# A normalising and attention kernel: sums of three pairs moved, and the first maximum put inside a projection tile

### What is the reference?

```python
# layer 0
M = jnp.einsum('bhmn,bhen->bhme', K, V)
Out = jnp.einsum('bhme,bhmn->bhen', M, Q)
Out = conv1x1(Out.reshape(b, c, h, w), Wo, bo) + X      # then a batch norm
# layer 1
xn = _group_norm(xf, gamma, beta)
qkv = jnp.einsum('oc,bcl->bol', w_qkv, xn) + b_qkv[None, :, None]
q, k, v = jnp.split(qkv, 3, axis=1)                     # 8 heads of 64 channels
weight = jnp.einsum('bct,bcs->bts', q * scale, k * scale)
weight = jax.nn.softmax(weight, axis=-1)                # 1024 x 1024 for each head
a = jnp.einsum('bts,bcs->bct', weight, v)
hid = jnp.einsum('oc,bcl->bol', w_proj, a.reshape(b, c, L)) + b_proj[None, :, None]
return (xf + hid).reshape(b, c, h, w)
```

### What does the change do?

In the second layer, the sums of the pair before are moved from behind the first scores to behind the second scores, directly ahead of the first weighing, and written in a bank of the maxima's tensor in place of one of the weighing's. The query tiles go in other banks. The first of a pair's maxima is issued in the middle of the fourth projection tile, and VectorE's and ScalarE's order of work follows. The last pair of all keeps its order.

```diff
--- before.py
+++ after.py
@@ -286,7 +286,7 @@
             return mx[:, k % NH * HALF:(k % NH + 1) * HALF]
 
         def q_bank(half):
-            return psum[3 - half][:, half]
+            return psum[1 + half][:, half]
 
 
 
@@ -851,8 +851,8 @@
                                     act.wait_ge((sum_step, last_sums)[half], (LAST_SUMS, 0)[half] + max(before, 1))
                             act.activation(probs[:, i % SLOTS, :, cols], psum[half][:, :, :], ACT.Exp,
                                            scale=SCALE).then_inc(probs_ready, 1)
-                        if p and more and i == 0:
-                            copy_sums(b, p - 1, psum[2][:, 0])
+                        if p and more and i == 1:
+                            copy_sums(b, p - 1, psum[3][:, 0])
                         if not more:
                             if i == 0:
                                 for h in range(NH):
@@ -1292,10 +1292,14 @@
                     if not more:
                         end_add(pairs - 1)
                     next_qk(1)
-                    next_qk(2)
-                    if p >= 2:
-                        for h in range(NH):
-                            hid_lo(b, p - 2, h)
+
+                    def late_hid():
+                        if p >= 2:
+                            for h in range(NH):
+                                hid_lo(b, p - 2, h)
+
+                    if not more:
+                        late_hid()
                     if p == 0 and stage:
 
                         dve.wait_ge(xn_hi_done, FIRST_MADE + (b + 1) * CT)
@@ -1311,10 +1315,12 @@
                                 copied_max(m)
                             else:
                                 max_tile(m)
-                            if m == 0:
-                                next_qk(3)
-                            if p and m in (2, 4, 6, 8):
-                                invert_sums(b, p - 1, m // 2 - 1, 1)
+                            if m < 2:
+                                next_qk(2 + m)
+                            if m == 2:
+                                late_hid()
+                            if p and m in (4, 6, 8, 10):
+                                invert_sums(b, p - 1, m // 2 - 2, 1)
                         max_join(NH + (pairs + 1) * len(COPIED))
                         if p < PAIRS - 2 or not last:
                             end_add(pairs)
@@ -1547,12 +1553,14 @@
                     pe.wait_ge(work_free, n - 2)
                 return ps
 
-            def qk_tile(slot, i, before=lambda j: None):
+            def qk_tile(slot, i, before=lambda j: None, between=None):
                 of, half = QK_ORDER[i]
                 cols = slice(half * HALF, (half + 1) * HALF)
                 to = (q_bank, k_bank)[of](half)
                 for j in range(CT):
                     before(j)
+                    if between and j == CT // 2:
+                        between()
                     for k, (w, m) in enumerate(THREE):
                         last = pe.matmul(to, w_s[:, slot, of, w, j], xn[:, m, j, cols], start=(j == 0 and k == 0),
                                          stop=(j == CT - 1 and k == 2))
@@ -1589,6 +1597,9 @@
                         if more:
 
                             pe.wait_ge(k_free[0], pairs + 2)
+                    if i == 0 and half == 1 and more:
+
+                        pe.wait_ge(q_free[0], pairs + 2)
                     terms = [(k_hl[:, par, k, keys], q_hl[:, par, q, cols]) for k, q in ((HI, HI), (LO, HI), (HI, LO))]
                     if i == 0:
                         terms.append((ones_r, mx[:, cols]))
@@ -1611,7 +1622,6 @@
 
                             pe.wait_ge(k_free[1], pairs + 2)
                             pe.wait_ge(q_free[1], pairs + 2)
-                            pe.wait_ge(sums_copied, ONE + pairs)
                     for h in range(2):
                         head = slice((2 * p + h) * D, (2 * p + h + 1) * D)
                         last = pe.matmul(psum[2][h * D:(h + 1) * D, half], v_t[:, i, head],
@@ -1687,10 +1697,7 @@
                             if i == 1:
 
                                 pe.wait_ge(o_ready, ONE + pairs)
-                            if i == 2:
-
-                                pe.wait_ge(work_free, work.upto())
-                            qk_tile(p % 2, i)
+                            qk_tile(p % 2, i, between=next_max if i == QK - 1 else None)
 
                     made = [0]
 
@@ -1701,8 +1708,10 @@
                             if m == 0:
 
                                 pe.wait_ge(qk_hi_done, (pairs + 2) * QK - 1)
-                                pe.wait_ge(q_free[0], pairs + 2)
-                            if m == 1:
+                            if m == 3 and p:
+
+                                pe.wait_ge(sums_copied, ONE + pairs)
+                            if m == NT // 2:
 
                                 pe.wait_ge(qk_hi_done, (pairs + 2) * QK)
                             max_tile(1 - par, m)
@@ -1718,18 +1727,19 @@
                     next_max()
                     for i in range(NT):
                         scores(pairs, par, i, more)
-                        if p and more and i == 0:
-
-                            pe.wait_ge(k_free[1], pairs + 2)
-                            sums(pairs - 1, psum[2][:, 0])
                         if not more and i == 2:
                             sums(pairs - 1, psum[3][:, 0])
-                        next_max()
+                        if i != 1:
+                            next_max()
+                        elif p and more:
+
+                            pe.wait_ge(work_free, work.upto())
+                            sums(pairs - 1, psum[3][:, 0])
                         if i:
                             weigh(b, p, i - 1, more)
                             next_max()
                     weigh(b, p, NT - 1, more)
-                    assert made[0] == MAXES
+                    assert made[0] == MAXES or not more
                 def proj_steps(to, o, half, js):
                     cols = slice(half * HALF, (half + 1) * HALF)
                     slot, piece = o // 2, o % 2
```

### What did one profiled run look like?

How to read it: one execution, slowest core, us unless ns; L and a number is a source line. 1 busy time by engine, 2 the same in 40 slices (tenths; PEclk the granted TensorE clock), 3 DMA queues, 4 the chain that set the end, 5 groups by cost and what they waited for, 6 DMA issues and landing times.

```text
span 2450.3 us, 37583 instructions
## 1 busy us (share of the span) xinstructions
PE 2417.2 (99%) x12980; PEld 1610.7 (66%) x12980; DVE 1602.5 (65%) x2100; ACT 1165.6 (48%) x1563; POOL 1184.9 (48%) x590
## 2 busy tenths in 40 slices
PE   8999999999899999999999999999999999999999
PEld 7888888888655575557556655755575566557555
DVE  6554554555667756775677577567756765775677
ACT  4332333323355645654555456356545554562554
POOL 3330000000066755773766667467737665571674
PEclk9999999999899999999999999999999999999999
DMA  6332111013221251205122322512151233212021
GB/s 189 134 112 73 51 68 68 34 45 127 78 95 48 100 188 61 104 28 214 35 101 99 136 79 75 198 44 104 52 189 35 112 112 113 104 44 104 35 69 44
DMA packets 73977, 226.75 MB, mean 93 GB/s; under 512 B 12288, under 2 KB 12288, under 8 KB 72960
## 3 DMA queue, kind: packets, MB, share of 16 engines
q1 hardware_dynamic: 59296, 172.01, 19.8%
q0 software_dynamic: 14560, 52.96, 6.0%
HBM read 141.05 MB, written 71.30 MB: 87 GB/s over the span
## 4 chain that ended last, share of the span: by engine, by line
PE 94%; POOL 2%; DVE 2%; issue 1%; ACT 1%; DMA 0%; ACTq 0%; SPq 0%; POOLq 0%; DVEq 0%
PE psum L1617 18%; PE psum L1598 14%; PE psum L1557 14%; PE psum L1370 11%; PE psum L1389 7%; PE psum L1738 7%; PE psum L1568 7%; PE psum L1413 4%; PE psum L1441 4%; POOL a_all L613 2%; PE psum L1636 2%; PE psum L1487 2%; PE psum L1381 1%; PE psum L1657 1%; PE psum L1501 1%
## 5 line engine op out<-in xcount | busy, mean ns | idle before, releaser
L613 POOL TENSOR_TENSOR a_all<-a_all 128x1024 f32<-128x1024 f32 x410 | 1010.2, 2464 | 498.5 <-ACT a_all L852 463.4
L852 ACT ACTIVATE a_all<-psum 128x1024 f32<-128x1024 f32 x512 | 496.3, 1022 | 81.7 <-PE psum L1598 69.1
L1152 DVE TENSOR_REDUCE small<-psum 128x2 f32<-128x1024 f32 x326 | 399.0, 1226 | 167.6 <-PE psum L1568 167.6
L1617 PE MATMUL psum<-a_all 128*64 128x512 f32 x2048 | 495.7, 605 | 0.0
L1598 PE MATMUL psum<-r_all 64*128 64x512 f32 x3200 | 415.6, 392 | 3.4 <-ACT a_all L852 2.0
L1557 PE MATMUL psum<-r_all 128*128 128x512 f32 x1536 | 364.6, 396 | 4.5 <-DVE r_all L1269 4.5
L1598 PEld LDWEIGHTS psum<-r_all 64*128 64x128 f32 x3200 | 300.2, 185 | 72.6 <-ACT a_all L852 13.8
L1557 PEld LDWEIGHTS psum<-r_all 128*128 128x128 f32 x1536 | 286.2, 189 | 84.9 <-issue 23.3
L1617 PEld LDWEIGHTS psum<-a_all 128*64 128x64 f32 x2048 | 124.0, 136 | 233.0 <-issue 172.6
L1370 PE MATMUL psum<-r_all 128*128 128x512 f32 x1152 | 271.7, 394 | 2.3 <-DVE r_all L1019 2.3
L1370 PEld LDWEIGHTS psum<-r_all 128*128 128x128 f32 x1152 | 215.2, 189 | 58.3 <-DVE small L1152 5.7
(11 more groups left out here) (157 smaller groups left out, 2628.0 us busy)
## 6 DMA issues: line engine op xcount, KB each, us to landing
r_all<-w_dram SPq DMA_DIRECT2D x48, 1024.0 KB, 5.0
xn_dram<-a_all POOLq DMA_DIRECT2D x56, 512.0 KB, 6.7
r_all<-xn_dram SPq DMA_DIRECT2D x7, 4096.0 KB, 15.3
a_all<-x SPq DMA_DIRECT2D x16, 1024.0 KB, 7.0
y_dram<-a_all SPq DMA_DIRECT2D x16, 1024.0 KB, 4.2
a_all<-y_dram SPq DMA_DIRECT2D x8, 2048.0 KB, 10.7
out<-a_all SPq DMA_DIRECT2D x28, 512.0 KB, 4.0
a_all<-sums SPq DMA_DIRECT2D x192, 64.0 KB, 2.0
```

The lines of the kernel that those rows point to most:

```text
L613: pool.tensor_tensor(to, probs[:, 0, :, cols] if i == 1 else to, probs[:, i % SLOTS, :, cols], ALU.add).then_inc(sum_step, 1)
L852: act.activation(probs[:, i % SLOTS, :, cols], psum[half][:, :, :], ACT.Exp, scale=SCALE).then_inc(probs_ready, 1)
L1152: dve.reduce_max(max2[:, :, tile, half], of[:, :, :], AX_X).then_inc(work_free, 2)
L1617: last = pe.matmul(psum[2][h * D:(h + 1) * D, half], v_t[:, i, head], probs[:, i % SLOTS, h, half * HALF:(half + 1) * HALF], start=(i == 0 ...
```

### What were the times without the change?

| what | value |
|---|---|
| time, median of 3 runs | 2454.15 us (2452.81 to 2454.8) |
| the profiled execution | 2451.95 us, its span 2450.3 us |
| TensorE matmuls, busy | 2417.2 us (99%) |
| VectorE, busy | 1602.5 us (65%) |
| ScalarE, busy | 1165.6 us (48%) |
| GpSimd, busy | 1184.9 us (48%) |
| granted TensorE clock, mean | 0.996 |
| scores (L1598) | 415.6 us, 3200 matmuls |
| weighing (L1617) | 495.7 us, 2048 matmuls |
| query and key tiles (L1557) | 364.6 us, 1536 matmuls |

### What did the forecast say?

The prediction took TensorE, busy 99% of the span, as the bound. A net +0.14 to +0.25 us in each of 23 pairs with sums, nothing in 8 first pairs, gave +3 to +6 us: 2457 us, range 2449 to 2463.

### What happened to the run time?

New time over old: 1.0064, so slower.

The changed kernel takes 2469.47 us (2469.12 to 2470.09, 4 runs) against 2454.28 us: a ratio of 1.0064, 95% interval 1.0051 to 1.0077, so 15.2 us slower. The forecast had the right side and a fifth of the size (+3 us), and the time lies above its range (2449 to 2463 us). Slower by more than 0.2% had been given a chance of 0.30.

A forecast was written before the change was run, and what follows sets the result against it.

The forecast's parts named there:

- 0.14 to 0.25 us for each pair of heads: Head of each of 23 pairs with sums: net loss predicted, +3 to +6 us over the kernel.
- about 0.1 once more: Fourth projection tile: leaving and entering it for the maximum was to cost about 0.1 us once more.
- The maximum's price of 0.33 us: Maximum inside the projection tile: its own 0.33 us on TensorE, a cost that was there before the change.
- 0.44 to 0.54 us: Before the first scores: their start moves 0.44 us later, perhaps 0.1 more if the first reduction is late.
- Perhaps 0.1 more if the first reduction is late: Ahead of the scores: VectorE's first reduction, 1.84 us after its maximum, might delay their start by another 0.1 us.
- The exponentials, no longer covered by the sums, would hold the second scores: After the first scores: exponentials start 1.28 us later, the second scores need them, and the sums had covered something.
- 1.28 + 2.57 + 0.1 = 3.95 us: From first scores to sums: exponentials' start, then the first-pair distance to the matmul after the second scores, plus 0.1.
- The expected 0.30 us of gain behind the scores: From first scores to first weighing in a pair with sums: 4.97 us predicted, where it was 5.27.
- The third maximum's wait for VectorE: After the sums: about 0.27 us, 0.17 of waiting and 0.10 of a colder start, removed by the change.
- In first pairs nothing in all: The 8 first pairs: one maximum less after the scores pays for one before, -0.1 to +0.1 us each.
- 23 pairs with the loss: Pairs with sums at their start: only these 23 were to lose, +3 to +6 us in all.
- The way to a faster kernel, 2448 us: Maximum slips into the tile unbroken, exponentials stay covered: each pair keeps 0.27 us; faster by over 0.2% given 0.13.

### Why the prediction missed the size

The forecast was +3 us, slower by way of 0.14 to 0.25 us for each pair of heads that has the sums of the pair before at its start, and nothing for an image's first pairs, which have none. Measured were +15.2 us: from the turn of its maxima (one transposing matmul at its start) to its first weighing, a pair with sums takes 0.57 us longer and a first pair 0.45.

**Main cause, shown.** The change issues a pair's first maximum, two matmuls of 64 rows, in the middle of a projection tile of full-height (128-row) matmuls. TensorE pays for each change between the two: the last matmul before it lasts about 0.1 us longer until the next starts, and the first matmul behind it another 0.11 us (starts of single matmuls inside the tile are 0.227 us apart; 0.32 on going over to the maximum, 1242.45 to 1242.77; 0.43 from the maximum to the tile, 1242.77 to 1243.20; 0.335 from the tile's first matmul to its second, 1243.20 to 1243.54). These two changes more, the break, make 0.42 us a pair, 31 x 0.42 = 13 us of the 15.2. Three kernels show it: with that maximum left out the kernel took 2446.15 us, 23.3 less, of which only 7 are its own streaming (and up to 2.7 come from a single pair, whose standstill shrank); with two such matmuls more in the same break 2475.96 us, and with the same two in a break of their own 2488.05, 12.1 us for nothing but the second break. Taking the first kernel and adding the 7 us back, and what that single pair gained, puts the change without the break at 2453 to 2456 us, an estimate: about the time of the kernel before. The Trainium skill, "TensorEngine Tiling (Array Packing)", section "Key Properties", has it that changing the tiling mode, not just the tile, drains TensorE; the 0.32 us before a change agree with that, and the 0.335 us behind it come on top here.

**The balance at the head of a pair with sums.** Its +0.57 us are three terms. The break costs 0.42. The wait of the third maximum for VectorE, gone as one maximum went ahead of the scores, gives about 0.30 back, as 0.12 is left of the 0.42: with the sums put back behind the first scores the stretch from turn to first weighing was 14.12 us, and before the change 14.00. The sums' new place costs 0.46 (14.12 to 14.58), since they no longer cover the exponentials; how little that says of the time is told below.

**Step by step.**

- The break of the tile was priced at "about 0.1 once more": the step that failed. The maximum's price of 0.33 us already held one slow first matmul (0.23 + 0.11), and with the 0.1 that made one change of shape in the sum. The break adds two: from the tile to the maximum and from the maximum back to the tile, whose first matmul is slow as well. The start of the scores was to move by 0.44 to 0.54 us; it moved by 0.66.
- Perhaps 0.1 more if the first reduction is late: the trace does name VectorE as what ended the weight loads' idle time before the second maximum, but the last matmul ahead of it stands 0.327 us before it, and the same 0.327 us stand in front of the first maximum in the kernel with a second break in the tile (1250.53 to 1250.85), where VectorE had no reduction under way. So nothing measurable was waited for here: the six matmuls behind the break take 1.59 us in place of 1.36 through their slow first one (0.11) and the change at their end (0.1).
- The exponentials, no longer covered by the sums, would hold the second scores: right. The exponentials start 1.28 us after the first scores in both kernels, and with half of the first ones left out the changed kernel took 2457.64 us, 11.8 us less.
- The sums were to start 1.28 + 2.57 + 0.1 = 3.95 us after the first scores: mis-sized as well, it was 4.18. The 2.57 us were read from the start of the exponentials to a weight load, which in an unbroken run stands 0.22 us ahead of its matmul; a matmul's row had to be compared with a matmul's row (with 0.22 more the sum is 4.17). The expected 0.30 us of gain behind the scores came out at 0.10.
- The third maximum's wait for VectorE was to go: right, but a like one stands behind the exponentials. The sums now write in the maxima's bank and need the reduction of the maximum in it. In the changed kernel the exponentials end later and hide that; with half of the first ones left out, the reduction ended at 1245.69 and the sums started at 1245.93.
- In first pairs nothing in all: wrong by the same price. These have the break too, and their weighing came 0.45 us later.
- 23 pairs with the loss: it is 31, and with 0.57 and 0.45 us instead of 0.14 to 0.25 the sum is three to five times as large. Of some 13 us that the lower figure, 0.14, leaves out, about 9 are the break (0.22 us in each of 23 pairs, 0.45 in each of 8) and about 5 the start of the sums (0.20 in each of 23).
- The way to a faster kernel, 2448 us, asked for a maximum that slips in without a break and for exponentials that are still covered. Neither was so.

**What the sums' place is worth.** With the sums back behind the first scores, and the maxima left early, the first weighing came 0.46 us earlier in a second pair, 8.5 us over all pairs, and the time stayed at 2469.2 us. Most of the gain was lost to GpSimd, whose chain of additions per pair takes some 33 us and had been just in time for the sums of an image's fourth pair: TensorE's waits for it rose from 0.5 to 4.7 us, and the stretches behind the first weighing by 7.1 us, of which about 5.5 stand in those fourth pairs. So in time the maxima's part costs all of it. Why the chain's first addition is longer there (2.83 us against 2.38), and what made the rest of the 7.1 us, stays open.

### What carries over to other kernels?

On a TensorE that is never idle, count the changes between full-height and 64-row matmuls as work: here one costs 0.2 us, nearly a matmul of 512 columns, so small pieces belong next to pieces of their own shape, not in a gap of another's accumulation. Before moving work away from between a producer and its consumer, ask what wait it was covering, and what the freed bank or engine will wait for next. And judge a saving at the head of a stage only after following the side engine with the longest chain (here GpSimd, 33 us of additions for each pair) to the place where TensorE needs its result.

### What did the runs show of the hardware?

- A change of shape on TensorE has two parts: about 0.1 us before it, and 0.11 us behind the first matmul after it (0.335 us to the second start, where 0.227 is the pitch). That second part also follows a wait: in the changed kernel each half of the second scores, after waiting for its exponential, has its first pair of matmuls 0.335 us from its second.
- The two parts stand in both directions: from 128 rows to 64 (0.319 us ahead of the maximum, 0.335 from the second maximum to the scores behind it) and back (0.43 us from the maximum to the tile, which is the pitch and both parts, then 0.335).
- A releaser named on a short idle time of the weight loads need not be a cause: the row of the second maximum names VectorE, with the same 0.327 us ahead of it that stand, in the kernel with a second break, ahead of a maximum that waits for no reduction.
